# Second buffers for the Q and K parts, a projection with its rows in reading order, and unread products between the steps of the last batch, in a one-core mixer, attention and expert layer

**Profiler page.** How to read it: one execution, slowest core, us unless ns; L and a number is a source line. 1 busy time by engine, 2 the same in 40 slices (tenths; PEclk the granted TensorE clock), 3 DMA queues, 4 the chain that set the end, 5 groups by cost and what they waited for, 6 DMA issues and landing times.

```text
span 829.2 us, 16409 instructions
## 1 busy us (share of the span) xinstructions
PE 725.4 (87%) x6104; PEld 427.8 (52%) x6104; DVE 591.1 (71%) x1347; ACT 437.4 (53%) x619; POOL 174.8 (21%) x223
## 2 busy tenths in 40 slices
PE   5998857899999999999999999999999534999991
PEld 4785433455455546445546445546444421666661
DVE  4877986788888876877876877886853240467665
ACT  3254821056676666675665665665678211555550
POOL 4142432000000002140132040042051311032333
PEclk9999985579999999999999999999999755999996
DMA  4000456123463203213223113120000104122200
GB/s 147 27 26 2 159 175 183 51 43 57 93 115 55 44 14 53 40 19 53 41 69 53 35 22 55 34 74 2 4 2 24 54 20 121 39 59 55 69 23 22
DMA packets 22044, 46.34 MB, mean 56 GB/s; under 512 B 5561, under 2 KB 14828, under 8 KB 19920
## 3 DMA queue, kind: packets, MB, share of 16 engines
q1 hardware_dynamic: 19056, 37.94, 20.1%
q0 software_dynamic: 2656, 6.31, 2.3%
q10 hardware_dynamic: 256, 1.05, 0.3%
HBM read 28.62 MB, written 15.95 MB: 54 GB/s over the span
## 4 chain that ended last, share of the span: by engine, by line
PE 70%; DVE 16%; issue 4%; DMA 3%; ACT 3%; ACTq 1%; POOL 1%; SPq 0%; POOLq 0%; DVEq 0%
PE ps L863 15%; PE ps L933 14%; PE ps L1092 8%; PE ps L906 8%; PE ps L654 8%; DVE mx L1549 6%; DVE mxb L1549 4%; PE ps L1111 4%; PE ps L873 3%; PE ps L980 2%; PE ps L913 2%; PE ps L728 2%; DMA xt<-in_L_attn_x_dram 1%; PE ps L747 1%; PE ps L996 1%
## 5 line engine op out<-in xcount | busy, mean ns | idle before, releaser
L1302 ACT ACTIVATE pT<-ps 128x1024 f32<-128x1024 f32 (+1 forms) x320 | 283.1, 939 | 137.0 <-PE ps L913 94.1
L1549 DVE TENSOR_REDUCE mx<-ps 128x1 f32<-128x512 f32 (+2 forms) x448 | 265.8, 646 | 80.9 <-PE ps L863 46.7
L863 PE MATMUL ps<-ks,qs 64*128 64x512 f32 (+3 forms) x768 | 212.9, 443 | 28.9 <-DVE mx L1549 12.4
L863 PEld LDWEIGHTS ps<-ks,qs 64*128 64x128 f32 x768 | 101.6, 196 | 165.0 <-DVE mx L1549 98.2
L933 PE MATMUL ps<-pT,vs 128*32 128x512 f32 (+3 forms) x1536 | 157.8, 498 | 0.2 <-ACT oT L1258 0.2
L906 PE MATMUL ps<-qs,ks 64*128 64x512 f32 (+3 forms) x768 | 123.9, 386 | 5.1 <-ACT turned_c L1283 1.7
L1549 DVE TENSOR_REDUCE mxb<-ps 128x2 f32<-128x256 f32 (+2 forms) x192 | 106.7, 597 | 13.8 <-PE ps L873 9.1
L1886 POOL COPY vs<-v_all 128x288 f32<-128x288 f32 x16 | 7.2, 455 | 347.2 <-PE ps L933 347.2
L906 PEld LDWEIGHTS ps<-qs,ks 64*128 64x128 f32 x768 | 68.7, 188 | 17.0 <-ACT pT L1302 9.2
L1092 PE MATMUL ps<-w_exp,hT_t 128*128 x140 | 69.9, 624 | 1.3 <-ACT hT_t L1341 1.3
L873 PE MATMUL ps<-eye_b,mask_k 64*128 64x64 bf16 (+1 forms) x768 | 69.2, 211 | 0.0
(11 more groups left out here) (221 smaller groups left out, 816.1 us busy)
## 6 DMA issues: line engine op xcount, KB each, us to landing
qs<-q_parts SPq DMA_DIRECT2D x60, 128.0 KB
ks<-k_parts SPq DMA_DIRECT2D x120, 64.0 KB
h_row<-h_sorted SPq DMA_DIRECT2D x35, 128.5 KB, 2.0
q_parts<-part SPq DMA_DIRECT2D x8, 512.0 KB
k_parts<-part SPq DMA_DIRECT2D x8, 512.0 KB
xt<-in_L_attn_x_dram SPq DMA_DIRECT2D x4, 512.0 KB, 4.4
w_exp<-in_L_ffn_expert_wv_dram SPq DMA_DIRECT2D x4, 512.0 KB, 10.0
w_exp<-n_L_ffn_expert_proj_dram SPq DMA_DIRECT2D x4, 256.0 KB, 11.2
```

What stands on the lines that cost most here:

```text
L863: last = mm(ps[:, ring_bank(n, 2 * k + r), a * nk:(a + 1) * nk], qs[g][rows(h, KZ), h // 2, t * P:(t + 1) * P], ks[g][rows(h, KZ), h // 2, ...
L1302: A(pT[k % 4][:, 0:w].rearrange("p (r q) -> p r q", r=2), ps[:, pair:pair + 2, 0:w // 2], ACT.Exp, scale=SCALE).then_inc(s_ex, 1)
L1549: V.tensor_reduce(to[:, heads[0] % 2, at:at + m, col], ps[:, ring_bank(n, idx), 0:m * nk].rearrange("p (h k) -> p h k", h=m), AX_X, ALU.ma ...
```

**Old kernel.**

| | us |
|---|---|
| median of three runs (lowest, highest) | 828.74 (827.43, 830.59) |
| the profiled execution | 831.01 |
| its span in the profile | 829.2 |
| TensorE busy | 725.4 (87%) |
| VectorE busy | 591.1 (71%) |
| ScalarE busy | 437.4 (53%) |
| GpSimd busy | 174.8 (21%) |

**Reference program.**

```python
x = _layernorm(x + mixer(x))
def _attn(x, ...):
    h = conv(_layernorm(x) * ln_w + ln_b)          # causal, 3 taps per channel
    q, k, v = jnp.split(h @ attn_w, 3, axis=-1)
    q = q * cos + _rotate_half(q) * sin
    k = k * cos + _rotate_half(k) * sin
    scores = jnp.where(causal, einsum('bqhd,bkhd->bhqk', q, k) / sqrt(D), -1e30)
    y = einsum('bhqk,bkhd->bqhd', softmax(scores), v).reshape(B, T, C)
    return y @ proj_w
def _moe(x, ...):
    h = _layernorm(x, ln_w, ln_b)
    expert_idx = jnp.argmax(h @ router_w, axis=-1)
    for e in range(E):
        gate_raw, value = jnp.split(h @ expert_wv[e], 2, axis=-1)
        y = silu(gate_raw) * value @ expert_proj[e]
        out = out + jnp.where((expert_idx == e)[..., None], y, 0.0)
    return out
x = x + _attn(x); x = x + _moe(x)
out = _layernorm(x_in + x)
```

**Patch.**

- The four buffers of the parts of Q and K become two sets, used in turn by even and odd batches; the second set lies on the slot of group 3. VectorE and GpSimd wait for the store of two batches before, not of the one before. The semaphores are by Q or K and by set.
- The staging of group 0 (12 DMAs, from ScalarE's queue as before) waits for the stores of batch 0 alone, not of batches 0 and 1, and stands ahead of the copy of V of batch 2. SyncE no longer waits for the stores of batches 0 to 2 ahead of the staging of group 1. ScalarE waits for all stores before it clears the slot of group 3.
- ScalarE writes the turned result so that the eight slices that the projection reads lie one behind the other; before, each slice was read at a stride of eight elements.
- TensorE computes products that nothing reads: 1 ahead of the last turn of the attention's output, then 2, 2, 19, 2 and 3 ahead of batch 3's five steps, and 32 behind them.

```diff
--- before.py
+++ after.py
@@ -240,7 +240,7 @@
         hc = [ra(f"hc{u}", [P, T]) for u in range(2)]
         tq = [ra(f"tq{k}", [P, T]) for k in range(2)]
         tr = [ra(f"tr{k}", [P, T]) for k in range(2)]
-        part = [[ra(f"part{k}_{j}", [P, T]) for j in range(2)] for k in range(2)]
+        part = [[[ra(f"part{k}_{j}", [P, T])] for j in range(2)] for k in range(2)]
         st = [ra(f"st{u}", [P, CH, 6]) for u in range(2)]
         mv = [ra(f"mv{u}", [P, CH, 2]) for u in range(2)]
         hv = [ra(f"hv{u}", [P, 4, CH]) for u in range(2)]
@@ -261,6 +261,12 @@
         pi = ra("pi", [P, CH, D])
         ph = ra("ph", [P, CH, G])
         phc = ra("phc", [P, CH, G])
+
+        r3 = Region()
+        r3.at = region + 3 * 2 * 2 * T * 4
+        for k in range(2):
+            for j in range(2):
+                part[k][j].append(r3(f"part{k}_{j}b", [P, T]))
 
         rb = Region()
         qs, ks = [], []
@@ -381,8 +387,7 @@
         s_sum = [sem(f"qk_summed{k}") for k in range(2)]
         s_high = [sem(f"high_part_ready{k}") for k in range(2)]
         s_low = [sem(f"low_part_ready{k}") for k in range(2)]
-        s_high_st = [sem(f"high_parts_stored{k}") for k in range(2)]
-        s_low_st = [sem(f"low_parts_stored{k}") for k in range(2)]
+        s_stored = [[sem(f"parts_stored{k}_{p}") for p in range(2)] for k in range(2)]
         s_dve = sem("dve_step")
 
         s_clear = sem("slots_cleared")
@@ -574,14 +579,11 @@
                 for k, dram in ((0, q_parts), (1, k_parts)):
                     dst = dram[m].rearrange("g r j d s t -> j (g r) (d s) t")
                     sp.wait_ge(s_high[k], m + 1)
-                    sp.dma_start(dst[0], part[k][0][:, :]).then_inc(s_high_st[k], 16)
+                    sp.dma_start(dst[0], part[k][0][m % 2][:, :]).then_inc(s_stored[k][m % 2], 16)
                     sp.wait_ge(s_low[k], m + 1)
-                    sp.dma_start(dst[1], part[k][1][:, :]).then_inc(s_low_st[k], 16)
-
-
-            for k in range(2):
-                sp.wait_ge(s_high_st[k], 16 * (NB - 1))
-                sp.wait_ge(s_low_st[k], 16 * (NB - 1))
+                    sp.dma_start(dst[1], part[k][1][m % 2][:, :]).then_inc(s_stored[k][m % 2], 16)
+
+
             def max_rows(n, g):
                 sp.wait_ge(s_mn, n + 1)
                 for r in range(2):
@@ -606,8 +608,8 @@
             sp.wait_ge(s_es, NEU)
             stage(sp, 1, 0)
             for u in range(2):
-                sp.wait_ge(s_high_st[u], 16 * NB)
-                sp.wait_ge(s_low_st[u], 16 * NB)
+                for p in range(2):
+                    sp.wait_ge(s_stored[u][p], 64)
                 sp.wait_ge(s_vc[u], 2)
             load_experts((0, 1))
             max_rows(2, 2)
@@ -935,6 +937,11 @@
                                   start=(j == 0), stop=(j == 4 * half + 3), skip_group_check=True)
                     last.then_inc(s_pv, 1)
 
+            def keep_turning(bank, n, cols=2 * P):
+
+                for _ in range(n):
+                    mm(ps[:, bank, 0:cols], ident, w_qkv[:, 0:cols], start=True, stop=True)
+
             def turn_max(n, par, bank):
                 pe.wait_ge(s_mg, n + 1)
                 pe.sem_inc(s_mgr, 1)
@@ -975,9 +982,8 @@
                 pe.wait_ge(s_oca, b + 1)
                 take_pair((PROJECT, b))
                 at = PAIR[PROJECT, b]
-                oc = turned_c[:, :].rearrange("c (p r) -> c p r", r=CH)
                 for r in range(CH):
-                    last = mm(ps[:, at + r // 4, (r % 4) * P:(r % 4 + 1) * P], oc[:, :, r], w_proj[:, :],
+                    last = mm(ps[:, at + r // 4, (r % 4) * P:(r % 4 + 1) * P], turned_c[:, r * P:(r + 1) * P], w_proj[:, :],
                               start=(r % 4 == 0), stop=True, skip_group_check=True)
                 last.then_inc(s_pj, 1)
 
@@ -1061,11 +1067,14 @@
             for k in (NEU - 2, NEU - 1):
                 weigh(4 * NB - 1, 1, k)
             pe.wait_ge(s_on, 2 * 4 * NB - 1)
+            keep_turning(7, 1)
             turn_out(4 * NB - 1, 1)
 
 
-            for what in (TURN_O, PROJECT, TURN_N, LOGITS, RANKS):
+            for what, n in ((TURN_O, 2), (PROJECT, 2), (TURN_N, 19), (LOGITS, 2), (RANKS, 3)):
+                keep_turning(7, n)
                 beside(what, NB - 1)
+            keep_turning(7, 32)
 
 
             pe.wait_ge(s_experts, 16 * 2 * NE)
@@ -1234,13 +1243,15 @@
             copy_v(1)
             clear_slots(1)
             clear_slots(2)
-            copy_v(2)
             for k in range(2):
-                act.wait_ge(s_high_st[k], 16 * 2)
-                act.wait_ge(s_low_st[k], 16 * 2)
+                act.wait_ge(s_stored[k][0], 32)
             act.wait_ge(s_clear, 1)
             stage(act, 0, 0, first=True)
+            copy_v(2)
             copy_v(3)
+            for k in range(2):
+                for p in range(2):
+                    act.wait_ge(s_stored[k][p], 64)
             clear_slots(3)
 
 
@@ -1271,7 +1282,8 @@
                     act.wait_ge(s_otr, b + 1)
                     if b > 0:
                         act.wait_ge(s_lg, b)
-                    A(turned_c[:, :], banks(at, 2), ACT.Copy).then_inc(s_oca, 1)
+                    A(turned_c[:, :].rearrange("c (r t q) -> c r t q", r=CH, t=KT),
+                      banks(at, 2).rearrange("c (t q r) -> c r t q", t=KT, r=CH), ACT.Copy).then_inc(s_oca, 1)
                 elif what == PROJECT:
                     act.wait_ge(s_pj, b + 1)
                     if b > 0:
@@ -1464,9 +1476,9 @@
                 dve.wait_ge(s_sin[k], m + 1)
                 V.tensor_tensor(tq[k][:, :], tq[k][:, :], tr[k][:, :], ALU.add).then_inc(s_sum[k], 1)
                 dve.wait_ge(s_sum[k], m + 1)
-                if m > 0:
-                    dve.wait_ge(s_high_st[k], 16 * m)
-                V.tensor_scalar(part[k][0][:, :].bitcast(U32), tq[k][:, :].bitcast(U32), HIGH, None,
+                if m > 1:
+                    dve.wait_ge(s_stored[k][m % 2], 32 * (m // 2))
+                V.tensor_scalar(part[k][0][m % 2][:, :].bitcast(U32), tq[k][:, :].bitcast(U32), HIGH, None,
                                 ALU.bitwise_and).then_inc(s_high[k], 1)
 
             copy_x(0)
@@ -1845,9 +1857,7 @@
 
             def low_part(k, m):
                 pool.wait_ge(s_high[k], m + 1)
-                if m > 0:
-                    pool.wait_ge(s_low_st[k], 16 * m)
-                G_.tensor_tensor(part[k][1][:, :], tq[k][:, :], part[k][0][:, :], ALU.subtract).then_inc(s_low[k], 1)
+                G_.tensor_tensor(part[k][1][m % 2][:, :], tq[k][:, :], part[k][0][m % 2][:, :], ALU.subtract).then_inc(s_low[k], 1)
 
             pool.wait_ge(s_set_dve, 1)
             weigh_x(0)
@@ -1875,8 +1885,8 @@
 
 
             for u in range(2):
-                pool.wait_ge(s_high_st[u], 16 * NB)
-                pool.wait_ge(s_low_st[u], 16 * NB)
+                for p in range(2):
+                    pool.wait_ge(s_stored[u][p], 64)
                 pool.wait_ge(s_vc[u], 2)
             for n in range(2):
                 G_.memset(vs[n][:, :, :, :].rearrange("p t h c -> p (t h c)"), 0.0).then_inc(s_vclear, 1)
```

**Effect.** New time over old: 0.983, so faster.

The changed kernel takes 814.43 us (median; 813.36 to 816.58) against 828.41 us for the kernel before, measured beside it (four executions of each), a ratio of 0.983 with a 95% interval of 0.980 to 0.986: 14.0 us less. The profiled execution took 816.58 us, its span is 814.8 us (before 829.2).

What follows compares the result with a forecast made beforehand. It took the wait for staged rows, TensorE's own chain with its strided projection, and the half clock after batch 3 as bounds; 3 + 4.8 + 8.5 = 16.3 us saved gave 812.5 us, range 806 to 820.

Steps and rivals of the forecast that it cites:

- front: Before TensorE's first score product: staging of group 0 may start some 4.5 us earlier; 3 us saved of an 11.5 us wait.
- middle: Projections of three batches: each falls to about 2.2 us, strided copy costs 0.2 more; 3 x 1.6 = 4.8 us saved.
- end: After batch 3 up to the first experts: unread products fit the gaps and keep the clock full; 8.5 us saved.
- The delay that was feared: At the front: copy of V of batch 2 stands behind twelve staging issues, and batch 3's K projection behind that copy.
- the strided copy ahead of it: In the middle, ahead of each projection: writing the turned result at a stride costs 0.2 us more.
- the two turns: After batch 3, with the clock full: two batches of turns give 0.9 us each.
- the ranks: After batch 3, with the clock full: the ranks give 0.3 us.
- The 3 us counted at the first experts: First expert products: up to 4.4 us, counted as 3 because the last gap leaves 3.7 us empty and the clock may halve.
- The strongest way to slower: After batch 3: clock stays at half despite the fillers, 19 take 16.4 and 32 take 27.5 us; about 838 us; slower 0.03.

**Why the prediction was right in sum, and in which terms it was not.**

The forecast was 812.5 us (16.3 us gained: front 3, middle 4.8, end 8.5); 814.4 us were measured, 14.0 gained. The direction and the sum held; the three terms did not, they measured 7.75, 0.4 and 6.2 us in the traces. One was 4.75 us too small, the other two 4.4 and 2.3 us too large, so that the sum came out within 2 us is luck.

**Main cause.** The kernel is faster because attention starts 7.75 us earlier (first maximum at 121.84 us instead of 129.59) and because the steps between batch 3's attention and the experts take 43.0 us instead of 49.3. With the front alone put back the kernel took 822.8 us (815.7 to 825.2), 8.4 more, and the first maximum came at 128.65 us. Without the unread products it took 818.5 us, 4.1 more, with executions that overlap (813.2 to 821.5 against 813.4 to 816.6 us); in the traces those steps took 47.7 us without them. The projection in reading order gained almost nothing as the kernel stood: read at a stride again, the kernel took 815.5 us, 1.1 more, because most of what the faster projection gains was lost again to falls of the clock, as told below.

**Front: mechanism right, size wrong.** The forecast had the staging of group 0 start 4.5 us earlier and feared that the K projection of batch 3 would be held up behind it; so it counted 3 us saved. No row gave the 4.5: batch 0 was stored at 96.0 us in the kernel before, 13.7 us ahead of the first issue there. In the trace of the changed kernel the first DMA of the staging is issued before activations that stand ahead of it in the program have run:

```profile
98.64 0.35 ACTq L543 DMA_DIRECT2D qs<-q_parts  x1
99.03 1.11 ACTq L546 DMA_DIRECT2D ks<-k_parts  x1
99.31 1.07 ACT L1192 ACTIVATE v_all<-ps 128x512 f32<-128x512 f32 x2
...
100.26 1.91 ACT L1200 ACTIVATE qs<-cos 128x2048 fp32r<-128x2048 f32 x1
```

The issues run from ScalarE's sequencer (ACTq) while its datapath is still copying V and clearing slots. They begin 11.1 us earlier than before, not 4.5. In the kernel before two things stood ahead of them:

```profile
108.53 1.09 ACT L1183 ACTIVATE v_all<-ps 128x512 f32<-128x512 f32 x2 [3.25 <-PE ps L777]
109.73 0.35 ACTq L538 DMA_DIRECT2D qs<-q_parts  x1
```

The copy of V of batch 2 waited for TensorE until 108.53 us, and the last store of batch 1 landed at 109.56 us by the trace's semaphore events, 0.17 us before the first issue; so the wait for that store ended last. With the front put back the copy began earlier, at 107.40 us, and the first issue still came 0.17 us behind that landing (109.72 and 109.89 us). With the copy alone ahead again, and the wait for batch 0 only, the first issue came 0.1 us behind the copy's start, at 106.48 us. So moving the copy gives most of the 11.1 us, but only together with the shorter wait. The Trainium skill, "Perfetto Trace Analysis", section "Sequencer Loop", says that the sequencer pushes engine instructions into a queue, where they wait for their semaphores, and starts to execute control instructions in its own microcode; if a DMA issue is one of these, the issues that run ahead of the queued activations agree with it. The delay that was feared is small too: the K projection of batch 3 starts at 112.01 us against 111.77.

Early staging was not enough, though. Both halves of the front were tried in the kernel whose router is padded to 128 columns. With one set of buffers and the early staging the first maximum came at 127.2 us and the kernel was 5.0 us slower: the early reads and the stores were under way together, a store of batch 1 took 14.6 us where it had taken 7.0, and VectorE waited for it. With the second set and the late staging the kernel was 6.8 us slower by the medians, and TensorE waited 8.0 us for the rows even in the fastest execution, whose first maximum came at 124.7 us. So each half alone falls short of both (121.1 us). Whether one is worth more with the other is open: the two losses add up to 11.8 us, more than the front gives, but the slower executions of the late staging also had a lower granted clock, and by the first maxima each half gains something alone (129.6 us in the kernel before, 128.7 with the whole front put back).

**Middle: the term failed.** The step was "the projection falls to about 2.2 us, 1.8 less, three times, so 4.8 us". The projection did fall, 4.02 to 1.99 us, by 2.03 us each time (13.05 to 11.03 us from its start to the maxima behind it), and the strided copy ahead of it, counted at 0.2 us more, cost nothing (1.03 us in both). But in the profiled execution the granted clock then fell to 1.2 GHz at 366.6, 492.9 and 615.7 us, each time 0.7 to 1.0 us behind the end of the router's sixteen four-column instructions, and the stretches behind these grew from 11.2 to 13.6 us twice and from 24.2 to 25.1 us once: 5.75 us lost against 6.1 gained. TensorE counted as busy 4.00 of 4.00 us there. With the router's product padded from 4 to 128 columns, at 0.1 us each, the clock did not fall in the middle and the kernel took 809.8 us, 4.6 less. The same padding in the kernel before gave nothing (829.2 against 830.3 us): there the same products do not bring a fall. With the strided projection, which left the router 0.85 us later, there was no fall in the middle either. Over all the traces nine of the fifteen four-column routers of batches 0 to 2 had a fall within 1.3 us of their end, and none of the fifteen padded ones, which stood at as many different times. So the few columns are part of the cause, and whether a fall follows depends on where in time they come; what exactly in their place decides was not isolated. The Trainium skill, "TensorE: Matmul & The Clock Gate", section "HAM oscillation — how this bites in real kernels", tells of waits between bursts of matmuls as what brings the clock down. The gaps behind batch 3 agree with it (a fall at 650.7 us in the kernel before); behind the router there is no such gap, and there the measurement decides.

**End: right but for the experts.** The forecast was 8.5 us. The products fit into their gaps as counted (8.4 us in 9.3, 14.1 in 17.5), and the clock stayed full through the five steps: the two turns give 0.9 us each as forecast, the projection 2.05 (4.11 to 2.06; forecast 1.7), the router 1.6 (3.59 to 1.96; 1.7), the ranks 0.4 (0.3). The 3 us counted at the first experts are the term that failed: TensorE is idle for 3.2 us behind the 32 products, the clock falls at 680.6 us, and the first two expert products take 3.78 us each as before. That this idle stretch is the reason was shown with 38 products in place of 32, in the kernel with the padded router: 0.7 us were idle, the clock stayed full and the first three took 1.98 us each. The kernel with the strided projection shows it too: its 32 products happened to end 0.5 us before the next one, and the first three took 1.98 us each.

**The strongest way to slower** was that the clock would stay at half in spite of the products, about 838 us. It did not: 19 products took 8.4 us and 32 took 14.1, 0.44 us each and not the 0.86 of the half clock.

**What to carry to other kernels.**

Place a DMA issue by the unmet waits ahead of it in its queue, not by the work ahead of it, and look at all of them: the one that ends last may be a store. When reads are moved forward among stores, look whether the stores end later and who waits for them; here that took a second set of buffers. When a step gets shorter and the stretch behind it longer, look at the granted clock there before looking for a new wait; here a product of four columns widened to 128 kept the clock. Unread products that fill a gap must reach close up to the next real one.

**What the runs showed of the hardware.**

- A stationary operand read at a stride of eight FP32 elements loads in 336 ns where the router's, read in order, loads in 192; the projection's sixteen instructions take 4.02 us instead of 1.99 at 2.4 GHz, and 4.11 instead of 3.79 at 1.2 GHz. The Trainium skill, "Advanced Engine Details and Errata", section "SBUF Cachelines", says that a read which meets a different cacheline each time pays a penalty; the rows agree.
- The granted clock can fall while TensorE is busy without a gap: at 366.6 us, behind 1.9 us of products with 4 columns each. The same sixteen loads with 128 columns took 1.98 us, and in the middle the clock stayed full in all five profiled kernels that had them.
- Executions of one kernel differ by some us, and the slower ones had the lower granted clock, averaged over the span: 815.7 us at 0.950 to 825.2 us at 0.937 with the front put back, 813.2 us at 0.934 to 821.5 us at 0.920 without the unread products, 812.6 us at 0.955 to 818.5 us at 0.947 with the padded router and the late staging. Where in the slower ones the clock fell was not seen, as one execution of each kernel was profiled.
- An engine's DMA issues can run ahead of its own queued work: the first read was issued at 98.64 us, ahead of activations at 99.31 and 100.26 us that precede it in ScalarE's program.
